# Moving the query features of a graph and linear-attention block from its tail into its dense stage

## The diff under test

The query product moves from the tail to the dense stage. There it has the query weights as its stationary operand and 128 rows of a tile as the moving one, so each tile has 48 matmuls of 128 columns, where the tail had 48 of 512 columns for four tiles. The features are made there (bias, Exp, Relu, minimum and sum) and stored in a table in HBM, which the tail loads by group. The tail's normalised x, its turns and its query steps go; its round has a new order, with two buffers for the sum. In the graph stages the absent slots' penalty, so far a mask computed and added by VectorE, is added in PSUM by a second float32r matmul, whose stationary operand GpSimd makes.

```diff
 # dense stage, TensorE, per tile
+        def queries(p):
+            for j in range(KD):
+                for k in range(KD):
+                    for n, (a, b) in enumerate(((0, 0), (0, 1), (1, 0))):
+                        last = e.matmul(pst[:, j * P:(j + 1) * P], wq[:, b, k, j * P:(j + 1) * P], xt[:, p, a, k * P:(k + 1) * P],
                                         start=(k == 0 and n == 0), stop=(k == KD - 1 and n == 2))
...
             product(p, wkv, ((psk[:, :], 0, D),)).then_inc(S["k_done"], 1)
-            e.wait_ge(S["v_taken"], i + 1)
+            if ahead:
+                e.wait_ge(S["lo_ready"], i + 3)
+            queries(p).then_inc(S["q_done"], 1)
             product(p, wkv, ((psv[:, :], D, 2 * D),)).then_inc(S["v_done"], 1)
 # dense stage, ScalarE, per tile
+            e.wait_ge(S["q_taken"], i + 1)
+            e.wait_ge(S["qf_ready"], i + 2)
+            e.activation(qe[:, :], pst[:, :], ACT.Exp)
+            e.activation(pst[:, :], pst[:, :], ACT.Relu).then_inc(S["qexp_ready"], 1)
+            e.wait_ge(S["qexp_ready"], i + 1)
+            e.wait_ge(S["qf_ready"], i + 3)
+            e.dma_start(dram["qt"].ap()[bass.ds(i * P, P), :], qo[:, p, :]).then_inc(q_out[p], 16)
 # dense stage, VectorE, per tile
+            e.tensor_tensor(by_chunk, by_chunk, K["bq"][:, :].unsqueeze(2).to_broadcast([P, KD, P]), ALU.add).then_inc(S["q_taken"], 1)
...
+            e.scalar_tensor_tensor(qo[:, p, :], qe[:, :], 1.0, pst[:, :], ALU.min, ALU.add).then_inc(S["qf_ready"], 1)
 # graph stages, VectorE, per item
-            c.link(e.tensor_scalar(pen[:, :], psb[:, SH:SH + SLOTS], -1.0, -NEG, ALU.add, ALU.mult))
-            e.tensor_tensor(s[:, :, :], psb[:, 0:SH].rearrange("p (h s) -> p h s", h=HEADS),
-                            pen[:, :].unsqueeze(1).to_broadcast([P, HEADS, SLOTS]), ALU.add).then_inc(S["s_taken"], 1)
-            e.wait_ge(S["s_taken"], i + 2)
-            c.link(e.tensor_reduce(mx[:, :], s[:, :, :], axis=AX.X, op=ALU.max))
+            spread = psb[:, 0:SH].rearrange("p (h s) -> p h s", h=HEADS)
+            c.link(e.tensor_reduce(mx[:, :], spread, axis=AX.X, op=ALU.max))
 # graph stages, TensorE, per item
-            e.matmul(psb[:, 0:SH + SLOTS], dm[:, :], y[:, :, :].rearrange("p a b -> p (a b)"), start=True, stop=True)\
+            e.matmul(psb[:, 0:SH], dm[:, :], y[:, :, :].rearrange("p a b -> p (a b)"), start=True, stop=False)
+            e.wait_ge(S["n_ready"], i + 2)
+            e.matmul(psb[:, 0:SH], not_at[:, :], absent[:, :, :].rearrange("p a b -> p (a b)"), start=False, stop=True)\
              .then_inc(S["a_done"], 1)
 # tail, TensorE, per round (turn_x and query are gone)
             if a:
-                e.wait_ge(S["xt_lo"], r * GT + 2 * GT)
-                for j in range(3):
-                    query(r, j, a, b)
+                e.wait_ge(S["z_ready"], r * GT + GT)
             if b:
                 turn_z(g, (0, 1))
             if a:
-                query(r, 3, a, b)
+                for j in (0, 1):
+                    spread_norm(r, j, a, b)
...
+                mix(r, 0, a, b)
...
+            if ahead:
+                measure(r + 1)
             if b:
+                for j in range(GT):
                     wait_bank(e, r, "w", j, a, b)
```

More of the change, by code:

```diff
@@ L131, in build @@
         K["incl"] = ksb("incl", [P, P])
[L132 to L145, removed]
+        dram = dict(h1t=h1t, h2t=h2t, yt=yt, slots=slots, qt=qt)
+        with ExitStack() as first:
+            sem = semaphores(nc, first)
+            pre = dict(w1=first.enter_context(nc.sbuf_tensor("w1_stage", [P, KD, ROW], f32)),
+                       qkv=first.enter_context(nc.sbuf_tensor("qkv_stage", [P, 12, D], f32)),
+                       att=first.enter_context(nc.sbuf_tensor("att_rep", [P, 2, HC], f32)),
+                       loaded=sem("weights_loaded"), src=dict(w1=W1, qkv=qkv_w, att=(as1, ad1)))
+            edges(nc, K, pre, src, dst, dram)
+            dense_in(nc, K, pre, x, qkv_b, gamma, beta, dram)
+        gat(nc, K, 1, b1, W2, as2, ad2, dram["h1t"], dram["h2t"], dram)
+        gat(nc, K, 2, b2, Wfc, None, None, dram["h2t"], dram["yt"], dram)
+        tail(nc, K, x, bfc, out_w, out_b, Wr, br, fW1, fb1, fW2, fb2, out, dram)
 def edges(nc, K, pre, src, dst, dram):
@@ L482, in tiles_in @@
     kf = sb("k_feat", [P, 2, D])
+    qe = sb("q_exp", [P, D])
+    qo = sb("q_feat", [P, 2, KD * P])
     vf = sb("v_rows", [P, 2, KD, P + 1])
@@ L572, in _ @@
         body(NT - 1, TRIPS, 0, ahead=False)
-        e.wait_ge(h_out[0], 16 * (TRIPS + 2))
-        e.wait_ge(h_out[1], 16 * (TRIPS + 1))
+        for o in (h_out, q_out):
+            e.wait_ge(o[0], 16 * (TRIPS + 2))
+            e.wait_ge(o[1], 16 * (TRIPS + 1))
     @block.vector
@@ L851, in gat_items @@
     dm = sb("edge_node", [P, P], f32r)
-    y = sb("edge_logit_diag", [P, 5, SLOTS], f32r)
+    y = sb("edge_logit_diag", [P, HEADS, SLOTS], f32r)
+    not_at = sb("edge_not_node", [P, P], f32r)
+    node = sb("slot_node", [P, 1])
+    sign = sb("sign", [P, 1])
+    iota_s, node_s = sb("iota_signed", [P, P]), sb("slot_dst_signed", [P, NITEMS])
+    absent = sb("minus_diag", [P, HEADS, SLOTS], f32r)
     twin = sb("ident_twice", [P, SLOTS])
@@ L947, in _ @@
         gather(1, 1)
+        e.sem_inc(S["n_ready"], 1)
+        e.wait_ge(S["neg_ready"], 3)
+        others(0)
+        others(1)
+        others(2)
         e.wait_ge(S["c_done"], 1)
@@ L1220, with tail @@
 GROWS = 96
-def tail(nc, K, wq, x, bfc, out_w, out_b, Wr, br, fW1, fb1, fW2, fb2, out, dram):
+def tail(nc, K, x, bfc, out_w, out_b, Wr, br, fW1, fb1, fW2, fb2, out, dram):
     with ExitStack() as st:
@@ L1383, in tail_groups @@
     GN = GT * P
[L1384 to L1386 removed]
+    xb, yb, t1, xn3, ob = (sb(n, [P, GT, D]) for n in ("g_x", "g_y", "g_sum", "g_zn", "g_out"))
+    z = sb("g_z", [P, 2, GT, D])
+    qp, zt = (sb(n, [P, 2, KD, GN], f32r) for n in ("g_q_parts", "g_zn_t"))
     qf = sb("g_q", [P, KD, GN])
[L1388 removed]
     rn = K["kv"][:, :, :].rearrange("p k d -> p (k d)")[:, 0:D]
@@ L1410, in tail_groups @@
     psc = st.enter_context(nc.psum_tensor("ps_counts", [P, D], f32))
-    names = ("xn_ready dve_apart chain_b xt_hi xt_lo t_turned sum_a sum_b sum_ready q_done qrelu_ready q_ready m_done m_taken rs_ready "
+    names = ("dve_apart chain_b chain_r sum_a sum_b sum_ready m_done m_taken rs_ready "
              "n_done qn_ready qp_hi qp_lo o_done z_ready var_ready sd_ready zs_ready zn_ready zn_ready_pool z_turned zt_hi zt_lo "
              "rt_done lt_ready r_done lg_ready re_ready sel_ready c_done c_taken gate_ready gt_done gs_ready h_done h_taken g_done "
-             "hg_ready hs_hi hs_lo w_done out_ready tail_chain pe_apart_t pool_apart_t r_taken").split()
+             "hg_ready hs_hi hs_lo w_done out_ready tail_chain pe_apart_t pool_apart_t act_apart_t r_taken").split()
     S = {n: sem("t_" + n) for n in names}
[L1416 to L1421, removed]
+    x_in, x_in2, y_in, q_in, stored = (sem("t_" + n) for n in ("x_in", "x_in2", "y_in", "q_in", "stored"))
+    USES = ([("n", j) for j in range(4)] + [("h", j) for j in range(2)] + [("o", 0), ("o", 1), ("o", 2), ("g", 0), ("g", 1), ("o", 3)]
+            + [("w", j) for j in range(4)])
+    PER = dict(h=2, n=4, g=2, w=4, o=4)
+    TAKEN = dict(h="h_taken", n="qn_ready", g="hg_ready", w="out_ready", o="z_ready")
     assert len(USES) % 4 == 0
@@ L1448, in rounds @@
     def rounds(e, body):
[L1450 to L1454, removed]
+        body(0, 0, True, False, True)
+        with e.Fori(0, NG // 2 - 1) as t:
+            h = e.snap(t)
+            for p in (1, 0):
+                body(e.snap(h * 2 + 2 - p), p, True, True, True)
+        body(NG - 1, 1, True, True, False)
+        body(NG, 0, False, True, False)
     @block.sync
@@ L1461, in tiles @@
             return a[bass.ds(g * GN + j0 * P, (j1 - j0) * P), :].rearrange("(j p) d -> p j d", p=P)
-        y = dram["yt"].ap()
+        y, q = dram["yt"].ap(), dram["qt"].ap()
         def load(g):
+            last = isinstance(g, int) and g == FULL
+            e.wait_ge(S["qp_lo"], g * KD + KD)
+            for j in range(GT):
+                row = (NT - 1) * P if last and j >= REST else g * GN + j * P
+                e.dma_start(qf[:, :, j * P:(j + 1) * P], q[bass.ds(row, P), :].rearrange("p (k n) -> p k n", k=KD)).then_inc(q_in, 16)
             e.wait_ge(S["sum_ready"], g * GT + GT)
             e.dma_start(xb[:, 0:HALF, :], tiles(x, g, 0, HALF)).then_inc(x_in, 16)
-            if isinstance(g, int) and g == FULL:
+            if last:
                 e.dma_start(xb[0:LAST, HALF, :], x[(NT - 1) * P:N, :]).then_inc(x_in2, 16)
@@ L1486, in _, with body @@
         e.sem_inc(S["hs_lo"], 2)
-        def body(r, a, b, ahead):
-            if b:
-                for j in (2, 3):
-                    wait_apart(e, S["zs_ready"], r, apart)
-                    e.tensor_scalar(xn3[:, j, :], z[:, j, :], r3[:, j:j + 1], n3[:, j:j + 1], ALU.mult, ALU.add)\
```

(213 more changed lines are left out.)

159 lines of the change are left out of this document (67 added, 92 removed).

## The computation

```python
xn = _layernorm(x, axis=-1)
x = x + gnn(xn, edge_index, ...) + mix(xn[None], ...)[0]
x = x + moe(_layernorm(x, axis=-1)[None], ...)[0]

def gat_conv(x, src, dst, W, a_src, a_dst, bias):
    h = (x @ W).reshape(n, H, C)
    e = leaky_relu(al_s[src] + al_d[dst], 0.2)
    w = exp(e - segment_max(e, dst)[dst])
    alpha = w / segment_sum(w, dst)[dst]
    return segment_sum(h[src] * alpha, dst) + bias

def mix(x, ...):                       # 8 heads of 64
    xn = layernorm(x) * ln_gamma + ln_beta
    q, k, v = split(xn @ qkv_w.T + qkv_b)
    q = elu(q) + 1;  k = elu(k) + 1
    kv = sum over nodes of k v;  k_sum = sum over nodes of k
    out = (q @ kv) / (q . k_sum + 1e-8)
    return out @ out_w.T + out_b + x
```

## The kernel as it stood

| what | value |
| --- | --- |
| time, median of 3 runs | 4356.41 us (4355.77 to 4358.77) |
| the profiled execution | 4359.62 us, span 4358.0 us |
| busy over the span | PE 3885.2, weight loads 3231.0, DVE 2718.8, ACT 1827.1, POOL 1091.6 us |
| dense stage, 110 to 1070 us | PE 935.28, DVE 420.93, ACT 495.92, POOL 170.80 us, granted clock 0.99 |
| most of layer 1, 1170 to 2240 us | PE 977.70, DVE 642.90, ACT 383.76, POOL 225.99 us, granted clock 0.96 |
| most of layer 2, 2330 to 3190 us | PE 730.72, DVE 684.17, ACT 384.19, POOL 221.72 us, granted clock 0.97 |
| tail, 3190 to 4358 us | PE 1028.75, DVE 778.55, ACT 485.31, POOL 452.07 us, granted clock 0.93 |

### One profiled run, no edit

The page is one execution under the profiler, slowest core; times in us unless marked ns, Lnnn a source line. Parts: engine busy times, 40 slices in busy tenths (PEclk is TensorE's granted clock), DMA queues, the critical chain, the costliest instruction groups (busy, mean ns, idle before and its releaser), DMA issues. The chain is left out here.

```text
span 4358.0 us, 75519 instructions
## 1 busy us (share of the span) xinstructions
PE 3885.2 (89%) x21216; PEld 3231.0 (74%) x21216; DVE 2718.8 (62%) x7709; ACT 1827.1 (42%) x3823; POOL 1091.6 (25%) x1192
## 2 busy tenths in 40 slices
PE   2799999999659999999999688888877999999997
PEld 1699999999659999999999466666655666666665
DVE  9544444444565565656555688888875777767664
ACT  0455555555323333333333344444433444444442
POOL 0333310000221111111111222222223444434442
PEclk9999999999879999999999799999988999999998
DMA  1112211111212222222222222222231111111110
GB/s 60 42 64 64 64 61 63 66 61 63 83 58 81 82 83 81 83 82 86 81 86 77 91 92 94 94 95 94 95 94 58 68 58 58 68 67 58 58 51 25
DMA packets 129768, 314.69 MB, mean 72 GB/s; under 512 B 30250, under 2 KB 30378, under 8 KB 129738
## 3 DMA queue, kind: packets, MB, share of 16 engines
q1 hardware_dynamic: 94106, 229.71, 15.2%
q0 software_dynamic: 21824, 41.50, 3.3%
q10 hardware_dynamic: 13808, 43.13, 2.5%
HBM read 211.29 MB, written 126.24 MB: 77 GB/s over the span
## 5 line engine op out<-in xcount | busy, mean ns | idle before, releaser
L1172 PE MATMUL ps_h<-w_next,features_t_parts 128*128 128x346 f32 (+2 forms) x7680 | 1516.0, 346 | 31.5 <-ACT next_rows L1023 21.7
L1172 PEld LDWEIGHTS ps_h<-w_next,features_t_parts 128*128 128x128 f32 x7680 | 1249.8, 189 | 156.5 <-issue 54.2
L985 ACT ACTIVATE features_t<-ps_t,bias_c 128x128 f32<-128x128 f32 x1296 | 370.6, 369 | 443.0 <-PE ps_t L1166 436.4
L940 POOL TENSOR_TENSOR features_t_parts<-features_t,features_t_parts 128x512 fp32r<-128x512 f32 x160 | 202.3, 1264 | 1303.4 <-ACT features_t_parts L992 1303.4
L670 PE MATMUL ps_h<-w,x_norm_t 128*128 128x346 f32 x2844 | 466.9, 322 | 1.5 <-DVE x_norm_t L598 1.5
L670 PEld LDWEIGHTS ps_h<-w,x_norm_t 128*128 128x128 f32 x2844 | 458.2, 189 | 8.7 <-issue 1.9
L974 ACT ACTIVATE weights<-exponents 128x260 f32<-128x260 f32 x164 | 69.3, 422 | 587.4 <-DVE exponents L1075 587.4
L1166 PE MATMUL ps_t<-ident,state 128*128 128x128 f32 x1296 | 209.0, 284 | 101.2 <-DVE state L1100 98.5
L1166 PEld LDWEIGHTS ps_t<-ident,state 128*128 128x128 f32 x1296 | 143.4, 141 | 186.0 <-issue 152.2
L1100 DVE SCALAR_TENSOR_TENSOR state<-state,base_scale,ps_a 128x256 f32<-128x256 f32 x648 | 267.2, 474 | 1.4 <-PE ps_a L1158 1.3
L1912 PE MATMUL ps_rot<-mix_out_w,g_q_parts 128*128 128x512 f32 x960 | 255.1, 423 | 0.4
(11 more groups left out here) (336 smaller groups left out, 6365.9 us busy)
## 6 DMA issues: line engine op xcount, KB each, us to landing
state<-h_table SPq DMA_DIRECT2D x166, 520.0 KB, 3.4
h_table<-next_rows SPq DMA_DIRECT2D x80, 520.0 KB, 2.7
h_table<-h_rows ACTq DMA_DIRECT2D x79, 520.0 KB, 2.7
gnn_out<-next_rows SPq DMA_DIRECT2D x80, 256.0 KB, 2.0
x_rows<-in_x_dram SPq DMA_DIRECT2D x78, 256.0 KB, 2.5
g_x<-in_x_dram SPq DMA_DIRECT2D x39, 512.0 KB, 3.4
g_y<-gnn_out SPq DMA_DIRECT2D x19, 1024.0 KB, 8.0
out_dram<-g_out POOLq DMA_DIRECT2D x19, 1024.0 KB, 4.7
```

The costliest lines, as they stand in the source:

```text
L940: e.tensor_tensor(ft[:, p, 1, D:HC], ff[:, 1, :], ft[:, p, 0, D:HC].bitcast(f32), ALU.subtract).then_inc(S["second_ready"], 1)
L985: last = e.activation(ff[:, j, b * P:(b + 1) * P], pst[:, b * P:(b + 1) * P], ACT.Relu, bias=bcol[:, 4 * j + b:4 * j + b + 1])
L1172: last = e.matmul(out, ft[:, p, a, k * P:(k + 1) * P], w[:, b, k, c0:c1], start=(k == 0 and n == 0), stop=(k == KH - 1 and n == 2))
```

## Timing with the edit

New time over old: 1.0391, so slower.

The changed kernel takes 4527.65 us (4526.16 to 4528.99) against 4357.51 us for the kernel before in the same runs: ratio 1.0391, 95% interval [1.0373, 1.0409], slower by 170 us. The profiled execution has a span of 4524.5 us.

A forecast was written before the change was run, and what follows sets the result against it. TensorE was taken to bound the dense stage, layer 1 and most of the tail, VectorE's chain layer 2. The sum 258 + 10 - 270 - 35, about -37 us, gave 4320 us, range 4230 to 5070 us.

The forecast's parts named there:

- The price of a short matmul: Dense stage: each of 3792 added 128-column matmuls was taken at 68 ns, 258 us in all.
- The row that was leaned on: Profile row of a batch of four 16-column matmuls with full weight load, 104 ns each, latency included.
- rival of two records per matmul: Dense stage: 128 columns no faster than four-pass float32, 132 ns per record; 1001 us longer, about 5060 us; no separate chance.
- case of 110 to 150 ns each: Dense stage: at this cost per added matmul the kernel takes about 4480 to 4630 us; no separate chance.
- the main estimate: Whole kernel: 68 ns per added dense-stage matmul, giving 4320 us, about -37 us; chance of faster 0.46.
- That TensorE bounds the dense stage: Dense stage: TensorE busy 935.3 of 960 us, so whatever is added to it is paid in full.
- the new ScalarE and VectorE steps: Dense stage: Exp, Relu and three VectorE steps per tile, like the stores, should hide.
- The tail: From 3190 us: loses 296 us of TensorE work (query product, turns of x), about 270 us counted as gained.
- the router's chain: Tail: the reordered round keeps a chain through router, gates and hidden features, so 270 of 296 us are gained.
- The graph layers: Two VectorE steps go per item, 0.22 and 0.42 us, against a second matmul; gain 35 us, loss about 10 us.
- Layer 1: First layer of the graph stage: bound by TensorE, loses about 10 us to the second matmul.
- Layer 2: Second layer of the graph stage: bound by VectorE's chain, about 80 items, gains 35 us.

## Afterwards

### Why the prediction was wrong

The prediction was 4320 us, faster by 37 us; measured was 4527.65 us against 4357.51 us. Its chances, 0.49 for slower and 0.46 for faster, had left the direction open.

- **The price of a short matmul, the step that failed.** The prediction priced the 3792 float32r matmuls of 128 columns that the dense stage got by their moving columns: 61 ns in proportion to the wide ones (164 ns for about 345 columns), raised to 68 ns, and so 258 us. It gave the load of their stationary columns (the weight loads, PEld in the profile) no price of its own. They took 114 ns each, 432 us, and the dense stage got 427.5 us longer. This is the main cause of the slowdown: the load of 128 stationary float32r columns sets the pace, and 128 moving columns don't hide it. With 64 moving columns and the same load a batch of 48 still took 5.44 to 5.53 us, against 5.47 us; with 64 stationary columns and all 128 moving ones it took 3.04 us; in bf16, with constant operands, 2.85 us. With the product in the wide form, 12 matmuls of 512 columns per tile (2.94 us) and the turn that this needs left out, the kernel took 4322.82 us, 0.9921 of the kernel before. The Trainium skill's "TensorE: Matmul & The Clock Gate", section "LDWEIGHTS (loading the stationary operand)", says that a load takes as many ns as it has columns, divided by 1.2: 107 ns for 128. The trace, with 114 ns per matmul, agrees within 7 ns. By that section of the Trainium skill the term would have been estimated at 3792 times 0.107, about 406 us. The section "Weight-path perf modes — Fast Weight Load (FWL) and DoubleRow" of the Trainium skill's "TensorE: Matmul & The Clock Gate" says that a faster load is on for 128 columns of a type other than FP32. The 59 ns in bf16 agree with that, and float32r, at 114 ns, shows no such gain here.
- **The row that was leaned on could not show the price, and the row that could was read at twice its price.** Four turns of 16 columns took 104 ns each, and the prediction put most of it down to latency. That reading was right: the four take 0.42 us and the last one alone 0.21 us, so I estimate that they start (0.42 - 0.21) / 3, about 0.07 us, apart. But they are float32 turns whose operand has only 16 rows, and their loads' records are 137 ns long, where those of the wide float32r products have 188. The row with the price was the key-value product of the dense stage: 8 records, each with 128 stationary and 129 moving columns, take 1.06 us, and one lasts 0.27 us, so they start (1.06 - 0.27) / 7, about 0.11 us, apart (an estimate), as the query matmuls do, (5.47 - 0.27) / 47. These records are float32's, and what sets their pace no run shows. The prediction used it only for its rival of two records per matmul, 264 ns. Its case of 110 to 150 ns each, 4480 to 4630 us, is what happened; the prediction named it beside the main estimate but built neither the sum nor its rival on it.
- **That TensorE bounds the dense stage: right.** It was busy for 1419.22 of 1420 us between 170 and 1590 us of the kernel after. Every added microsecond was paid, and the new ScalarE and VectorE steps (two per tile on VectorE, not three) and the stores were hidden, as said.
- **The tail: right in kind, too large.** 270 us were expected and 206.2 came. The query product and the turns that went had 296 us; TensorE's busy time fell by 276 us, at a granted clock of 0.90 in place of 0.93, and its idle time grew by 69 us. The largest waits are for VectorE's choice of experts (56.7 us, before 18.1) and for the turned sum's low parts (29.8 us). The prediction had counted 26 us for the router's chain; it did not see that the chain itself would double, from 4.42 to 8.96 us in a round, mostly because small VectorE steps took 1.1 us in place of 0.2 while GpSimd worked beside them (read from the traces; no run moved that work away).
- **The graph layers: the total was twice as large, and most of it came in the other layer.** Together they were said to win 25 us and won 53.5. Layer 1 was said to lose 10 us, as bound by TensorE, and won 38.1. Its turns had waited 25.2 us for VectorE's state, and that wait is gone; TensorE is now busy all the time. The other 13 us are TensorE's own busy time (1123.76 to 1110.80 us), and why it fell isn't shown. VectorE's busy time fell by 74 us there (670.65 to 596.19 us), of which the two steps of the mask explain about 51 us (80 times 0.64 us, an estimate). Layer 2 was said to win 35 us, as bound by VectorE, and won 15.4: VectorE did 63 us less, but a wait of 9.6 us for its low parts of the features grew to 59.3 us. Each is read from the two traces; no kernel with the penalty alone was run.

The terms: dense 427.5 us in place of 258, both layers -53.5 in place of -25, tail -206.2 in place of -270. The errors are +169.5, -28.5 and +63.8, together +205, which with the weights' -1.3 is the distance from -37 to +166.5. The dense term alone turns the sign: with it measured and the others as forecast, the sum would have been +132.

### What to carry to other kernels

Price a matmul by its longer half: the stationary columns it loads or the moving columns it streams. For float32r a load of 128 columns took 114 ns here, which about 240 moving columns at the 0.476 ns of the wide rows would cover (114 divided by 0.476, an estimate), so a product that moves to a smaller tile should swap its operands or keep its moving side wide. To read such a price from a batch, take the last record's own length off before dividing. And when work leaves a stage that it bounded, ask which chain is left and what runs beside it: here 69 of 276 us came back as waits, most of all for a chain of small VectorE steps.

### What the runs showed that was not expected

- Halving the moving columns to 64 made the kernel 63 us slower (4590.72 against 4527.65 us), though the batches took as long as before. TensorE was busy all the time in the rows, yet its granted clock fell to 0.50, the 1.2 GHz level, for about 3 us right after 48 matmuls of 64 columns, and rose again during the wide products; with 128 columns it stayed at 1.00. The long value matmuls come in every second tile of the rows read. What brings the clock down there stays open. A busy TensorE in the profile is thus no proof of the full clock.
- float32r at 128 moving columns is not slow in itself: with half the stationary columns a matmul took 63 ns, next to the 61 ns that the wide rows give by proportion.
- The penalty added in PSUM by a second matmul shows 46.5 us of TensorE's busy time in 164 items, and both graph layers still got shorter.
- Small VectorE steps of 0.19 us took 1.1 us in the rounds of the tail in which GpSimd added the sum beside them, and 0.19 us in the last round, in which it didn't.
